# VectorE's periods of the sequences stage, written out without a loop

## The edit

VectorE's 36 periods are written one behind the other, with no loop and so no jump back. TensorE, ScalarE, GpSimd and SyncE call `periods` as before and keep their loops of two periods. The instructions that VectorE carries out on data, and their order, are the same; addresses and semaphore values that hung on the loop's counter become constants.

```diff
-        def periods(eng, begin, end):
+        def periods(eng, begin, end, looped=True):
...
             def at_edge(m):
                 given = lambda s, k: s if 0 <= m - k < B else None
                 return [given(s, k) for s, k in zip(stages(0, m), range(5))]
+            if not looped:
+                for m in range(B + 4):
+                    begin(*at_edge(m))
+                    end(*at_edge(m))
+                return
             for m in range(FIRST):
                 begin(*at_edge(m))
                 end(*at_edge(m))
...
             dve.wait_ge(cleared, 3)
-            periods(dve, period_begin, period_end)
+            periods(dve, period_begin, period_end, looped=False)
```

## What the kernel has to compute

```python
h = _L0_tok_ref(x, L0_tok_W, L0_tok_b)              # patches -> tokens
h = jnp.concatenate([h, txt], axis=1)               # 32 x 273 x 192
h = h + _L0_attn_ref(_layernorm(h, axis=-1), ...)   # attention block, one sequence at a time
h = h + _L0_ffn_ref(_layernorm(h, axis=-1), ...)    # 8 experts, top 2
...
# inside _L0_attn_ref
latent = jax.nn.silu(x_norm @ w_comp)
qkv = latent @ w_qkv
...
q_f = jax.nn.elu(rope(rmsnorm(q, qn_w))) + 1.0
k_f = jax.nn.elu(rope(rmsnorm(k, kn_w))) + 1.0
...
kv_states = jnp.cumsum(kv_input / safe_df_z[..., None], axis=1) * df[..., None]
out = (out_num / den).reshape(Bx, Lx, D)
attn_out = rmsnorm(out, memn_w) @ w_proj * jax.nn.silu(latent @ w_outgate)
x = x + attn_out
ffn_out = jax.nn.silu(xn @ w1) * (xn @ w2) @ w3
return x + ffn_out
```

## Baseline

| what | value |
|---|---|
| time, median of 3 runs | 2126.29 us (2124.93 to 2130.47) |
| time of the profiled execution | 2124.89 us |
| its span | 2122.8 us |
| TensorE (PE) busy | 1917.4 us, 90% |
| VectorE (DVE) busy | 1341.1 us, 63% |
| ScalarE (ACT) busy | 1161.0 us, 55% |
| GpSimd (POOL) busy | 752.0 us, 35% |
| DMA queue q8, instruction | 29 packets, 0.48 MB |
| DMA queue q14, instruction | 81 packets, 0.66 MB |

### One profiled run, no edit

The page is one execution under the profiler, slowest core; times in us unless marked ns, Lnnn a source line. Parts: engine busy times, 40 slices in busy tenths (PEclk is TensorE's granted clock), DMA queues, the critical chain, the costliest instruction groups (busy, mean ns, idle before and its releaser), DMA issues. The chain is left out here.

```text
span 2122.8 us, 46671 instructions
## 1 busy us (share of the span) xinstructions
PE 1917.4 (90%) x15392; PEld 1651.9 (78%) x15392; DVE 1341.1 (63%) x4451; ACT 1161.0 (55%) x2670; POOL 752.0 (35%) x702
## 2 busy tenths in 40 slices
PE   3899489999999999999999999981999999999997
PEld 3897267777777777777777777761999999999997
DVE  4222458888888888798889888942444444444442
ACT  2553346666666666666666666720554545454542
POOL 4100011434334343434343434332243434343434
PEclk9999669999999999999999999995999999999999
DMA  9852300101001010101010101014778787878784
GB/s 247 166 120 59 74 9 17 34 28 32 29 28 33 28 32 28 33 28 31 22 39 21 36 25 36 26 37 124 177 172 198 172 196 175 193 176 191 180 189 89
DMA packets 211702, 187.47 MB, mean 88 GB/s; under 512 B 52532, under 2 KB 192792, under 8 KB 211544
## 3 DMA queue, kind: packets, MB, share of 16 engines
q1 hardware_dynamic: 179480, 157.11, 27.8%
q0 software_dynamic: 32112, 29.23, 9.4%
HBM read 140.31 MB, written 48.09 MB: 89 GB/s over the span
## 5 line engine op out<-in xcount | busy, mean ns | idle before, releaser
L1631 POOL DMA_INDIRECT out<-task_out,task_ids x159 | 266.7, 1677 | 390.1 <-DVE task_out L1564 333.9
L1673 PE MATMUL psum<-task_w,task_hidden 128*128 128x192 f32 x1908 | 318.9, 326 | 0.5 <-DVE task_out L1562 0.5
L1673 PEld LDWEIGHTS psum<-task_w,task_hidden 128*128 128x128 f32 x1908 | 308.9, 190 | 0.8 <-issue 0.8
L1340 PE MATMUL psum<-back_t,w 96*128 96x273 f32 x1024 | 250.2, 397 | 2.4 <-ACT back_t L1037 2.4
L1174 POOL DMA_INDIRECT dispatched<-rows,dest x192 | 210.0, 1094 | 106.6 <-issue 55.1
L1340 PEld LDWEIGHTS psum<-back_t,w 96*128 96x128 f32 x1024 | 195.3, 192 | 52.9 <-issue 5.0
L1600 ACT ACTIVATE task_hidden<-psum,task_b 128x384 f32<-128x384 f32 x318 | 183.1, 581 | 81.4 <-PE psum L1662 80.0
L1590 ACT ACTIVATE task_w_hi<-task_w 128x768 fp32r<-128x768 f32 x106 | 83.8, 838 | 253.8 <-DMA task_b<-expert_b 253.8
L1137 POOL TENSOR_TENSOR v_ext<-v,gate_tmp 91x576 f32<-91x576 f32 x32 | 37.4, 1168 | 451.8 <-DVE gate_tmp L710 451.8
L352 PE MATMUL psum<-w_class,pixels_t 128*128 128x192 f32 (+1 forms) x840 | 141.3, 334 | 11.8 <-DVE pixels_t L255 11.6
L1562 DVE TENSOR_TENSOR task_out<-psum,task_b 128x192 f32<-128x192 f32 x159 | 57.0, 358 | 147.0 <-PE psum L1673 147.0
(11 more groups left out here) (217 smaller groups left out, 4444.3 us busy)
## 6 DMA issues: line engine op xcount, KB each, us to landing
task_w<-in_ffn_w SPq DMA_DIRECT2D x53, 576.0 KB, 4.2
task_w<-in_ffn_w SPq DMA_DIRECT2D x53, 384.0 KB, 4.4
task_w<-in_ffn_w SPq DMA_DIRECT2D x106, 192.0 KB, 4.5
pixels<-in_x SPq DMA_DIRECT2D x28, 672.0 KB, 11.7
task_rows<-dispatched SPq DMA_DIRECT2D x53, 288.0 KB, 3.4
h<-tokens SPq DMA_DIRECT2D x34, 204.8 KB
h_again<-tokens SPq DMA_DIRECT2D x34, 204.8 KB
out<-h SPq DMA_DIRECT2D x32, 204.8 KB
```

Source lines behind the costliest of these rows:

```text
L1340: last = MM(bank[FB[m] + j][:, 0:L], w12[:, kk, j, m * 128:(m + 1) * 128], xb[:, kk, :], start=(kk == 0), stop=(kk == 1))
L1631: nc.gpsimd.indirect_dma_start(out=out, out_offset=bass.IndirectOffsetOnAxis(ap=ids[:, u % 4, q:q + 1], axis=0), in_=ys[:, p, q, :], in_of ...
L1673: last = MM(DOWN[q % 2][:, 0:D], hid[:, p, m, q * 128:(q + 1) * 128], w2[:, p, m, :], start=(m == 0), stop=(m == NM - 1))
```

## Timing with the edit

The edit saved 1.6% of the run time.

| | before | after |
|---|---|---|
| time, median | 2125.61 us | 2089.8 us (2088.93 to 2091.21) |
| ratio to before | | 0.9837, 95% interval 0.9825 to 0.9848 |
| span of the profiled execution | 2122.8 us | 2088.2 us |
| its instructions | 46671 | 45136 |

The kernel became 35.8 us faster. The median of before now counts one run more than the 2126.29 us ahead of the prediction. Five lines of code are new in `periods`, so L751 of before is L756 now, L753 is L758 and L1248 is L1253.

The account below looks back on a forecast made before the run. TensorE was taken to bound the sequences stage, held up by VectorE's stalls at the loop's jump back; 12 times 2.51 us, about 30 us, off 2126.3 us gave 2096 us, with a range of 2088 to 2108 us.

Parts of the forecast that it names:

- What bounds the stage, and where the gain would come from: Sequences stage: TensorE bounds it, busy 68.56 of 70 us; VectorE's 12 waits at the loop's jump, 35.2 us, delay it.
- the gain a jump: VectorE's loop of two periods: a round of 71.85 us against 69.34 straight, 2.51 us a jump, about 30 us in all.
- The third estimate in the prediction: Steps at VectorE's loop: taking the 34.44 us step behind the jump as the straight one gives a gain of 36 us.
- TensorE's idle as a measure: TensorE's 12 waits before L1248 for VectorE's attention result: 27.0 us to gain, with some 0.7 us a jump in hand.
- The other loops stay hidden: Jumps of the other engines stay and were expected to cost nothing, as TensorE shows no wait of its own for them.
- The way to the slower side: VectorE's long straight code fetched too slowly: stalls of about 3 us twice a period, about 2,135 us; chance of slower 0.05.

## Review

### Why the prediction was right, and one term too small

**What bounds the stage, and where the gain would come from: right.** The prediction took TensorE as the engine that bounds the sequences stage, and VectorE's stall at the loop's jump back as what makes it wait. Before, the first instruction behind the jump stood 35.2 us in 12 waits that nothing in the profile ended, and TensorE idled 27.0 us in 12 waits for the attention result that comes just behind it. In the straight code both are gone. The 24 periods across the jumps take 829.75 us in place of 864.36, and these 34.61 us are the whole gain of the profiled execution.

**The main cause: the target of the far jump was fetched again while VectorE stood still, about 2.9 us each of 12 times, at a place where TensorE waited for it.** With the loop, its 12 jumps and its register instructions kept, and only the jump announced by one instruction at the top of the body, the kernel took 2087.05 us, against 2123.11 us for the kernel before on that chip and 2089.8 us for the straight code. With the straight code and 12 short jumps put in at the same places it took 2089.36 us: a jump over three instructions cost VectorE 0.54 us, of which at most 0.2 us reached the path. With four periods in a round, 5 far jumps in place of 12, it took 2107.23 us and had 5 stalls of 3.0 us. And with the loop split where VectorE waits for TensorE in any case, all 12 far jumps kept, it took 2088.43 us.

That the stall goes with a fetch is seen in the packets of the instruction queue. In the kernel before one of 8 KB starts inside each of the 12 stalls, 1.90 to 2.23 us before the first instruction of the body, and in the kernel with 5 far jumps one inside each of the 5. With the jump announced, no packet starts at any of the 12 jumps or between them, and stalls of some 0.4 us are left. That it is the arrival of this packet that ends the stall is read from these times; no record names it.

How long a body must be for its jump to stall, no run here shows: at the jump over two or four periods VectorE stood for 2.9 to 3.0 us on average, with a packet inside the stall, and at the jump over three instructions the small loop took 0.54 us, with the 44 packets of the straight code and no more. Straight on, the fetch cost no stall of this kind: 24 packets are fetched in the 24 straight periods, and VectorE has no wait for issue where it had them before.

**The size: the gain a jump was set too low.** The prediction took the first two periods across the loop, 37.41 + 34.44 = 71.85 us, against twice one step of the straight code ahead of the loop, 2 x 34.67 us. That gave 2.51 us a jump and 30 us in all. Over all 12 rounds the pair takes 864.36 / 12 = 72.03 us, and the straight pair 829.75 / 12 = 69.15, so a jump costs 2.88 us and twelve 34.6 us. One pair of steps was too small a sample: 0.18 us were missing on one side and 0.19 on the other, and times 12 that is 4.4 of the 5.8 us between the 30 forecast and the 35.8 measured. Of these 4.4 us, 1.6 come from a fall of TensorE's clock behind one of the 12 jumps, which the first pair doesn't hold (the last section shows it). Nearly all of the rest of the 5.8 us lies between the trace's difference, 34.6, and that of the median times. The third estimate in the prediction, 36 us, which took the step behind the stall as the straight one, came nearest by luck: its straight pair, 68.88 us, was 0.27 too low and its pair in the loop 0.18 too low, and the two errors partly cancel.

**TensorE's idle as a measure: also too low.** The prediction took the stall as on the path less some 0.7 us that TensorE has in hand, which gave 27 us. A stall was 35.2 / 12 = 2.93 us, and a jump cost 2.88 on the path, or 2.75 without the fall of the clock, so that 0.05 to 0.2 us of it was hidden and not 0.7. TensorE's idle before its waiting instruction was 27.0 us, while its idle time over the whole stretch fell by 28.2 us and its busy time by 6.4. The waits that went were not all that the stalls had cost.

**The other loops stay hidden: right.** TensorE, ScalarE and GpSimd still jump back every second period. If such a jump lay on the path, every second period of the straight code would be longer. From 424.30 us on the first nine steps alternate between 34.48 to 34.50 and 34.53 to 34.55 us, so at most 0.07 us a jump can be theirs; all 24 steps lie between 34.48 and 34.92. TensorE itself has no wait for issue between 350 and 1,460 us, neither before nor after; why none shows at its jump is open.

**The way to the slower side: it didn't come.** The fear was that long straight code would be fetched slower than it is used. There was no wait for issue at the instruction that had had them, and the steps stay between 34.48 and 34.92 us to the end of the stretch. The price that the prediction gave this way, about 2,135 us, was also summed wrongly: it took 52 stalls for 52 us. By its own terms 52 stalls of 3 us are 156 us, less 35 is 121, and half of that on top of 2126.3 us is about 2,187 us.

### What to carry to other kernels

A wait before the first instruction of a loop's body that nothing in the profile ends, once a round, was the price of the jump back here, and the packets of the instruction queue bore it out: they fell from 81 to 44 without the loop and to 21 with the jump announced. Where such a wait shows in another kernel, multiply it by the number of jumps and ask whether the engine that bounds the stage waits for what comes behind. Four ways worked on it here, in order of effort: announce the jump at the top of the body (2087.05 us), split the loop so that the jump stands where the engine waits anyway (2088.43 us), write the loop out (2089.8 us), or put more work in a round (2107.23 us: 5 jumps kept 5/12 of the stalls). To size such a gain, take the mean step over all rounds of the loop and not one pair of them.

### What the runs showed of the hardware that was not expected

**Behind four of the stalls TensorE's granted clock fell too.** In the kernel with four periods a round the step behind the first jump was 34.40 us, but behind three of the five it was 36.03. The table of busy time around one of these three (columns as above, with the granted clock third from the end):

```profile
672.60:674.50 1.90, 0.01 (x1) 0.02 (x1) 1.76 (x7) 1.08 (x3) 1.29 (x3) 1.00 0.16 46
674.50:678.00 3.50, 3.50 (x6) 1.55 (x7) 3.47 (x13) 1.29 (x6) 1.62 (x2) 0.59 0.20 58
678.00:685.00 7.00, 7.00 (x31) 5.63 (x30) 5.52 (x17) 3.70 (x9) 0.00 (x0) 0.96 0.01 1
```

TensorE had idled 2.46 us, and in the next 3.5 us the granted clock was 0.59; from 678 to 685 us it was 0.96 again. That cost 36.03 - 34.40 = 1.6 us. The 24 steps of that kernel took 849.17 us, 19.4 above the straight code: three falls of the clock are 4.9 us, five jumps at 2.75 us, the price without such a fall, are 13.7, and 0.8 us stays unexplained. In the kernel before it happened behind one jump of twelve, where the step was 36.04 us and 34.41 to 34.45 behind the others:

```profile
895.26:898.50 3.24, 3.24 (x7) 1.39 (x8) 3.21 (x12) 1.29 (x6) 1.50 (x2) 0.70 0.18 51
```

The length of the idle time alone doesn't decide it: with four periods a round the clock fell after 2.43, 2.46 and 2.80 us of it, but stayed at 1.00 after 2.49 and 2.59. The average of 2.88 us a jump in the kernel before holds this fall once; without it a jump costs (34.61 - 1.6) / 12 = 2.75 us. What decides in which round the clock falls is open.

**With the jump announced, no fetch of the loop's code shows at all.** The queue q14 carried 21 packets with the announcement, against 81 in the kernel before and 44 in the straight code, and none of them starts between the first of the 12 jumps and the last. The other instruction queue, q8, has none between 435.72 and 1275.90 us either. So, as far as these two queues show it, the announcement spares the fetch and does not only start it earlier. Why the loop's code is fetched anew without it and not with it is open.
